# First weight scales made earlier in a three-layer mixture-of-experts and attention kernel: sums turned in held banks, a shared first norm, twelve extra products

### What does this kernel compute?

```python
x = x + 0.5 * ffn(layernorm(x), Wg, routing_bias, W1, W2, W3, Ws1, Ws2, Ws3)
x = x + attention(layernorm(x), W_qkv, W_out)      # 16 heads of 64, causal, softmax
x = x + 0.5 * ffn(layernorm(x), ...)               # the same weights

def ffn(x):                                        # E = 8 experts, K = 4 chosen, H = 341
    gate = x @ Wg.T + routing_bias
    weights = softmax(gate where among the top 4 of its row) * mask
    out = swiglu(x, Ws1, Ws2, Ws3)                 # the shared expert
    eo = swiglu(x, W1[e], W2[e], W3[e])            # each expert e over all rows
    return out + sum over e of eo * weights[e]
def swiglu(u, w1, w2, w3):
    h = u @ w1.T; v = u @ w2.T
    return (sigmoid(h) * h * v) @ w3.T
```

### What was edited?

- The transpose and the product that turn and spread the first group's sums no longer take banks of their own. They write beside the weights that lie in two banks of the shared expert, in columns from 384 on, once those banks have been read by `copy_weights`, and signal by semaphores of their own.
- Of the four tiles of the first layer norm ScalarE scales two and VectorE two.
- Twelve 128x128 products of the identity with itself (`warm`), which nothing reads, are issued on TensorE: eleven after the transpose of the gate weights, one after the first norm's transposes.
- `PREPARE` turns the first group's sums at another place and one more transpose later; the orders of all engines are drawn anew over their whole length. In the first letters of TensorE's list the second native tile (N) now stands behind the gather and the spread (G, S) and ahead of the split hidden tiles (h); on ScalarE it now stands behind the first measure (M) and four splits (P). VectorE's list ends with eleven steps that it has no work for (l).

```diff
--- before.py
+++ after.py
@@ -72,9 +72,9 @@
 NU = len(UNITS)
 
 SCORED = {0: ([3], [0, 1]), 2: ([1], [2]), 3: ([2, 0], [3, 4])}
-
-
 SCORED_AT = {0: [0], 2: [2, 3]}
+
+
 HALVES = [[0, 1, 2], [3, 4]]
 SUMMED = HEAD + 1
 SEGS = []
@@ -96,9 +96,10 @@
 DOWN_LAG = 4
 
 NATIVE = 2
-
-
-PREPARE = {-3: "t0 u0", -2: "c0 m0 m1", -1: "v0", 1: "u1 g0 t1 m2", 2: "s0 p0 q0 t3 p1 q1 m3 v1 g1", 3: "r0",
+WARMING = 12
+
+
+PREPARE = {-3: "t0 u0", -2: "c0 m0 m1", 1: "u1 t1 g0 m2 v0", 2: "s0 p0 q0 t3 p1 q1 m3 v1 g1", 3: "r0",
            4: "t2 s1 u2 v2 p2 q2 v3", 5: "r1 r2 u3 m5", 6: "q3 p3", 7: "m4", 8: "g2 r3", 9: "s2",
            10: "t4 p4 u4 v4 q4 m6 t5", 11: "m7 r4", 12: "v6 m8 p5 u5 q5", 13: "v5 g3", 14: "s3 r5 u7",
            15: "u6 t6 q6 p6", 16: "q7", 17: "t7 p7", 18: "v7 r6", 19: "u8 q8", 20: "t8 p8", 21: "r7 v8 r8"}
@@ -212,10 +213,10 @@
     def gather(self, g):
 
         assert all(n in self.measured for n in GROUPS[g])
-        self.add("gather_max", g=g, added=dict(self.added), use=self.bank())
+        self.add("gather_max", g=g, added=dict(self.added), use=self.bank() if g else self.turned[0][0])
 
     def spread(self, g):
-        self.add("spread_max", g=g, use=self.bank())
+        self.add("spread_max", g=g, use=self.bank() if g else self.turned[0][1])
         self.add("scale_units", g=g)
         if g == 0:
             while self.unscaled:
@@ -601,6 +602,8 @@
         for w in range(CHUNKS):
             self.add("load_attention_weight", w=w)
         norm = self.prologue(*layers[0], 0, 0)
+        for _ in range(WARMING):
+            self.add("warm", bank=self.free[-2])
         next(norm)
         self.prepare(-3)
         next(norm)
@@ -687,45 +690,46 @@
     "S": "spread_max", "U": "scale_units", "A": "measure_attention", "W": "split_attention_weight",
     "N": "native_hidden", "O": "multiply_native", "C": "copy_weights", "Q": "split_gate_weights",
     "B": "gate_weights", "R": "range_gather", "X": "range_scale", "Y": "sum_columns", "H": "last_hidden",
-    "L": "load_expert", "D": "store", "E": "share"}
+    "L": "load_expert", "D": "store", "E": "share", "F": "warm"}
 
 ORDER = {
     "gpsimd": (
-        "nLLLLLLLsLLfEEssssssssssEsssnsEssssWWWssfssssWWWsssnssWWsssYsssbspbppbnbpspppbsbspysbpppubbpspssbppp"
...
+        "LLnLLLLssssfELssELLsssEssssnssssssEWssWWWsssWWssssnWWsssfsssssbspYbbppnbppsppbbssppybssppubpbsppsbpp"
...
     ),
     "tensor": (
-        "BTTzTTNgGNSTTTGhhSTThTTdThhdhdhGddShTTTTddhhddTTdhGdhShddTTTTdddhRhTdTXhdzhTdTdhhdTddghhhdhddhhhdhdd"
...
+        "BFFFFFFFFFFFTTzFNTGTTSgNhhTGSTTTTThTddhhdhhGddShTTTddTdhhddTTdGhhShddTTTddTdhRhTdTXhhdzTdThhdTddghdh"
...
     ),
     "scalar": (
-        "lBCzNNMMMPPPPMrsPhhsssPPhPPsPhhPPMMhhsMhPPPsssAAPhhPsssAhhAAhAAssPPPAAPhhsPlhPsQshzPssPPhhZWPsWWhhsh"
...
+        "lBCzNMMMPPPPNPMshrhsPPPhsPPPPhsshMMhhsMhPPPssAAhAsPhssPhAshhAAAssPPPAPAhhsPlPhhsssQzPPPhZhssPWWhsWhh"
...
     ),
     "vector": (
-        "nMMzgGrSUPPPOOPPjGhhSUPPhPPMMMhPPPhchGhSUhPPPcMMMMhhPPcGhShhUnPPPchRPPhXhPhczPhPhPccPghhhrjQhhchhhcn"
...
+        "nlMMzGSgPPPPUOOrhPGjShPPUhPPPPPhhMMMchGhSUhPPPMMMMchPcPhGhShhUnPPPchRPPhXhhPcPzhPPchQgrPhchhjhchhhhc"
...
     ),
 }
 
@@ -885,6 +889,8 @@
         rstd_made = signal("rstd_made")
         w_top_made = signal("w_top_made")
         var_made = signal("var_made")
+        more_xn_made = signal("more_xn_made")
+        first_gathered, first_spread = signal("first_gathered"), signal("first_spread")
         eps_made = signal("eps_made")
         xn_made = signal("xn_made")
         shift_made = signal("shift_made")
@@ -946,6 +952,7 @@
             ahead_by = ps[:, pairs:pairs + NT * E * E].rearrange("p (t i j) -> p t i j", t=NT, i=E)
             return by_expert(NT * E), ahead_by, by_expert(pairs + NT * E * E)
 
+        beside = lambda g: 0 if g else 3 * P
         kind_of = lambda c: w_scale[:, c // 2:c // 2 + 1]
 
         def raw_free(q, s):
@@ -1052,6 +1059,7 @@
                     q.wait_ge(var_made, s["i"] + 1)
                     q.wait_ge(consts_made, consts)
                     q.wait_ge(xn_made, s["i"])
+                    q.wait_ge(more_xn_made, min(s["i"], 1))
                     pool.tensor_scalar(neg_mean[:, :], moments[:, :, 0], -1.0, None, ALU.mult)
                     pool.tensor_scalar(var_eps[:, :], moments[:, :, 1], LN_EPS, X_SCALE ** -2, ALU.add, ALU.mult
                                        ).then_inc(eps_made)
@@ -1159,7 +1167,10 @@
 
             for s in in_turn(steps, "tensor"):
                 kind = s["kind"]
-                if kind == "gate_weights":
+                if kind == "warm":
+                    q.wait_ge(consts_made, consts)
+                    pe.matmul(psum[s["bank"]][:, 0:P], ident[:, :], ident[:, :], start=True, stop=True)
+                elif kind == "gate_weights":
                     use = s["use"]
                     q.wait_ge(consts_made, consts)
                     q.wait_ge(small_in, 32)
@@ -1169,17 +1180,23 @@
                     for by, count in s["added"].items():
                         if count:
                             q.wait_ge(measured[by], count)
-                    bank_free(use)
-                    pe.transpose(psum[use.bank][0:5 * len(GROUPS[g]), 0:P], greatest[g][:, :], ident[:, :]
-                                 ).then_inc(filled[use.bank])
+                    if g:
+                        bank_free(use)
+                    else:
+                        q.wait_ge(drained[use.bank], use.n + 1)
+                    pe.transpose(psum[use.bank][0:5 * len(GROUPS[g]), beside(g):beside(g) + P], greatest[g][:, :], ident[:, :]
+                                 ).then_inc(filled[use.bank] if g else first_gathered)
                 elif kind == "spread_max":
                     g, use = s["g"], s["use"]
                     kinds = 5 * len(GROUPS[g])
                     q.wait_ge(greatest_made, g + 1)
                     q.wait_ge(more_made, more)
-                    bank_free(use)
-                    pe.matmul(psum[use.bank][:, 0:kinds], ones[0:kinds, :], spread[g][:, :], start=True, stop=True
-                              ).then_inc(filled[use.bank])
+                    if g:
+                        bank_free(use)
+                    else:
+                        q.wait_ge(drained[use.bank], use.n + 1)
+                    pe.matmul(psum[use.bank][:, beside(g):beside(g) + kinds], ones[0:kinds, :], spread[g][:, :], start=True,
+                              stop=True).then_inc(filled[use.bank] if g else first_spread)
                 elif kind == "turn_weights":
                     n, k, use = s["n"], s["k"], s["use"]
                     i = n % RAWS
@@ -1208,6 +1225,7 @@
                 elif kind == "norm_turn":
                     use = s["s"].use
                     q.wait_ge(xn_made, s["i"] + 1)
+                    q.wait_ge(more_xn_made, 1)
                     bank_free(use)
                     for t in range(NT):
                         turn = pe.transpose(psum[use.bank][:, t * P:(t + 1) * P], xn[:, t, :], ident[:, :])
@@ -1404,7 +1422,7 @@
                         q.wait_ge(x_low, left.n)
                     elif isinstance(left, Use):
                         q.wait_ge(filled[left.bank], left.f + 1)
-                    for t in range(NT):
+                    for t in range(NT if s["i"] else NT // 2):
                         done = act.activation(xn[:, t, :], xs[:, b * NT + t, :], ACT.Identity, bias=xn_shift[:, t:t + 1],
                                               scale=rstd[:, t:t + 1])
                     done.then_inc(xn_made)
@@ -1558,20 +1576,36 @@
                 if kind == "gather_max":
                     g, use = s["g"], s["use"]
                     kinds = 5 * len(GROUPS[g])
-                    q.wait_ge(filled[use.bank], use.f + 1)
-                    v.tensor_reduce(greatest_of[g][:, :], psum[use.bank][0:kinds, 0:P], AX.X, ALU.max
-                                    ).then_inc(drained[use.bank])
-                    q.wait_ge(drained[use.bank], use.n + use.d)
+                    if g:
+                        q.wait_ge(filled[use.bank], use.f + 1)
+                    else:
+                        q.wait_ge(first_gathered, 1)
+                    made = v.tensor_reduce(greatest_of[g][:, :], psum[use.bank][0:kinds, beside(g):beside(g) + P], AX.X,
+                                           ALU.max)
+                    if g:
+                        made.then_inc(drained[use.bank])
+                        q.wait_ge(drained[use.bank], use.n + use.d)
+                    else:
+                        chained(made)
+                        chain()
                     v.tensor_scalar(spread[g][:, :], ident[0:kinds, 0:kinds], greatest_of[g][:, 0:1], 1 / HALF_SCALE,
                                     ALU.mult, ALU.mult).then_inc(greatest_made)
                 elif kind == "spread_max":
                     g, use = s["g"], s["use"]
                     pw, e = power[g], len(GROUPS[g])
```

(60 more changed lines are left out.)

### What did one profiled run look like?

The page is one execution under the profiler, slowest core; times in us unless marked ns, Lnnn a source line. Parts: engine busy times, 40 slices in busy tenths (PEclk is TensorE's granted clock), DMA queues, the critical chain, the costliest instruction groups (busy, mean ns, idle before and its releaser), DMA issues.

```text
span 650.3 us, 20977 instructions
## 1 busy us (share of the span) xinstructions
PE 633.4 (97%) x7846; PEld 416.7 (64%) x7846; DVE 591.8 (91%) x1653; ACT 565.4 (87%) x1110; POOL 498.4 (77%) x617
## 2 busy tenths in 40 slices
PE   5799999999999999999999999999999999999997
PEld 3477665656676566667657566756666667666566
DVE  4798889999999999999999999999999998888777
ACT  4999997999999999999989999998999996574654
POOL 4245695789999688899958899997799997664545
PEclk9899999999999999999999999999999999999999
DMA  7900000477889368779857898772789886100000
GB/s 204 276 8 1 2 2 2 82 135 119 143 120 159 66 110 130 129 138 134 130 73 101 125 157 137 123 152 42 127 132 151 135 140 98 35 18 2 17 2 18
DMA packets 226489, 62.97 MB, mean 97 GB/s; under 512 B 213202, under 2 KB 225620, under 8 KB 226388
## 3 DMA queue, kind: packets, MB, share of 16 engines
q1 hardware_dynamic: 226388, 61.64, 55.3%
HBM read 7.87 MB, written 1.05 MB: 14 GB/s over the span
## 4 chain that ended last, share of the span: by engine, by line
PE 92%; ACT 2%; DVE 2%; DMA 2%; issue 1%; SPq 0%; POOL 0%; DVEq 0%
PE bank L1156 27%; PE bank L1158 25%; PE bank L1157 25%; PE bank L1326 9%; PE bank L1289 5%; DMA pT<-paired 2%; PE bank L1191 1%; DVE probs L1802 1%; PE bank L1238 0%; PE bank L1194 0%; DVE glu L1715 0%; ACT qh L1397 0%; PE bank L1213 0%; DVE glu L1710 0%; DVE xs L1741 0%
## 5 line engine op out<-in xcount | busy, mean ns | idle before, releaser
L1119 POOL TENSOR_TENSOR glul<-glu,gluh 128x512 f16<-128x512 f32 x191 | 219.0, 1162 | 82.0 <-ACT gluh L1493 81.4
L1123 POOL TENSOR_TENSOR paired<-probs,paired 128x512 f16<-128x512 f32 x160 | 184.4, 1163 | 21.6 <-ACT paired L1518 20.0
L1472 ACT ACTIVATE glu<-bank,tanh_scale 128x512 f32<-128x512 f32 x167 | 112.3, 680 | 37.3 <-PE bank L1158 36.1
L1510 ACT ACTIVATE probs<-probs,exp_bias 128x128 f32<-128x128 f32 (+3 forms) x256 | 129.2, 552 | 2.6 <-POOL exp_bias L1131 2.6
L1802 DVE CUSTOM_DVE_ANT_0 probs<-bank,causal,score_scale 128x128 f32<-128x128 f32 (+3 forms) x256 | 126.3, 546 | 3.4 <-PE bank L1326 2.0
L1493 ACT ACTIVATE gluh<-glu 128x512 f16<-128x512 f32 x191 | 113.9, 621 | 16.6 <-DVE glu L1715 16.3
L1710 DVE SCALAR_TENSOR_TENSOR glu<-glu,bank 128x512 f32<-128x512 f32 x167 | 113.6, 680 | 13.8 <-ACT glu L1472 13.4
L1156 PE MATMUL bank<-w3h,gluh 128*128 128x128 f16 x708 | 124.7, 219 | 0.1
L1158 PE MATMUL bank<-w3h,glul 128*128 128x128 f16 x708 | 124.6, 219 | 0.0
L1157 PE MATMUL bank<-w3l,gluh 128*128 128x128 f16 x708 | 124.6, 219 | 0.0
L1715 DVE SCALAR_TENSOR_TENSOR glu<-glu,bank 128x512 f32<-128x512 f32 x167 | 114.8, 687 | 5.8
(11 more groups left out here) (244 smaller groups left out, 1605.0 us busy)
## 6 DMA issues: line engine op xcount, KB each, us to landing
pT<-paired SPq DMA_TRANSPOSE x160, 3.3
attention_raw<-in_L_attn_W_qkv SPq DMA_DIRECT2D x6, 256.0 KB, 5.5
xs<-in_L_attn_inputs SPq DMA_DIRECT2D x4, 256.0 KB, 4.3
vh<-in_L_ffn_W SPq DMA_DIRECT2D x6, 128.0 KB
pT<-in_L_ffn_W SPq DMA_DIRECT2D x6, 128.0 KB
out<-xs SPq DMA_DIRECT2D x3, 256.0 KB, 2.5
raw_more<-in_L_ffn_W SPq DMA_DIRECT2D x4, 128.0 KB
attention_raw<-in_L_attn_W_out SPq DMA_DIRECT2D x2, 256.0 KB, 6.5
```

The costliest lines, as they stand in the source:

```text
L1119: pool.tensor_tensor(glul[pair][:, :], g[:, :], gluh[pair][:, :], ALU.subtract).then_inc(glu_low)
L1123: pool.tensor_tensor(paired[n % PAIRED][:, 1, :], probs[n % PROBS][:, :], paired[n % PAIRED][:, 0, :], ALU.subtract).then_inc(probs_low)
L1472: act.activation(g[:, :], psum[b1.bank][:, :], ACT.Tanh, scale=tanh_scale[:, j:j + 1]).then_inc(tanh_made)
L1510: e = act.activation(pr[:, at:at + (qt + 1) * P], pr[:, at:at + (qt + 1) * P], ACT.Exp, bias=exp_bias[:, gp % 2, qt, head:head + 1], scale ...
```

### How fast was the old version?

| | |
|---|---|
| median of 3 runs | 652.08 us (651.74 to 652.24) |
| profiled execution | 652.0 us, span 650.3 us |
| TensorE (PE) busy | 633.4 us, 97% |
| VectorE (DVE) busy | 591.8 us, 91% |
| ScalarE (ACT) busy | 565.4 us, 87% |
| GpSimd (POOL) busy | 498.4 us, 77% |
| TensorE granted clock, mean | 0.997 |
| first transpose on TensorE, of the gate weights (L1166) | at 4.46 us, 0.24 us long, behind 4.5 us of waiting for a load |
| first norm's four tiles on ScalarE (L1408) | from 6.93 us, 1.65 us together |
| spread of the first group's greatest sums on TensorE (L1181) | at 16.11 us |

### Faster or slower?

About level: a run takes 0.38% less time than it did.

The changed kernel takes 649.72 us (median of 5 executions, 649.10 to 650.29) against 652.08 us before. The ratio is 0.9962, with a 95% interval of 0.9951 to 0.9973: faster by 2.4 us, 0.38%.

A forecast was written before the change was run, and what follows sets the result against it. TensorE, busy 97% of the span, was taken as the bound. 3.4 us (2.56 idle plus about 0.8 norm) plus 1.2 from the clock, less about 1 for waits, left 3.6: 652.1 - 3.6 = 648.5 us, range 646.3 to 651.3.

The forecast's parts named there:

- The front: Start of the kernel: over earlier, it should end the whole kernel earlier by about as much, 3.6 us net.
- an earlier first hidden tile: TensorE's first split hidden tile, at 22.00 us before: ScalarE's idle time and norm saving were taken as 3.4 us.
- ScalarE's idle time for the second native product: At the front ScalarE's first measure and splits stand behind that product; the 2.56 us idle was to be gained.
- the norm on two engines: First norm at the front: ScalarE's 1.65 us becomes about 0.85, so the transposes start about 0.8 us earlier.
- the clock that no longer drops: TensorE from 20 to 24 us: the granted clock, only 0.71 before, no longer drops, which gives 1.2 us more.
- what the front gives back: TensorE around 20 us: redrawn orders and fuller banks make it wait, losing about 1 us again.
- the sizes ahead of it: Front: twelve products of 0.2 us each fit the 2.4 us weight wait; sums turned about 11.3 us, scales about 4 us earlier.
- what the products do: TensorE at the front: the twelve added products may speed what follows; no size was given.
- a risk: Middle of the kernel: redrawn orders open new gaps of some 5 us, giving 653.5 us; slower had chance 0.06.
- The other side: Strongest way to be slower: VectorE and ScalarE 91% and 87% busy, new mid-kernel gaps, 653.5 us; slower 0.06.

### Why was the prediction right in direction and range, and where its steps missed?

The prediction was 648.5 us, 3.6 us faster, in a range of 646.3 to 651.3. The kernel went from 652.08 to 649.72 us, 2.4 us faster.

**The main cause.** The 2.4 us are the sum of two gains. About 0.9 us come from the new front: that far the changed kernel's trace is ahead of the trace before from 100 to 140 us. It gains this only with the twelve products, which bring TensorE to full clock from 8.8 us on, instead of 14.8 us without them: without the products that lead was -0.6 us, and the changed kernel took 653.44 us, ratio 1.0012 to the kernel before. About 1.4 us appear between 140 and 150 us, where a wait of 1.24 us for a transposed transfer is gone. The products alone, put into the kernel before, gain that part: ratio 0.9981 (0.9972 to 0.9990), 1.2 us, all of it between 140 and 150 us. With the old orders back from 104 us on the changed kernel keeps its gain within the intervals, ratio 0.9966 (0.9954 to 0.9979) against 0.9962. The two profiled executions differ by 0.4 us at 640 us, which these intervals cannot tell from nothing, so no gain of the orders redrawn behind that point is shown.

**Luck in the number.** The front was to give 3.6 us and gave 0.9, which alone would be about 651.2 us, just inside the range. What brought the time near the forecast are the 1.4 us at 140 us, for which the forecast had no term.

**Right in size, in part for another reason: an earlier first hidden tile.** The prediction added ScalarE's idle time for the second native product, 2.56 us, and 0.8 us from the norm on two engines, to 3.4 us. The first split hidden tile came at 18.55 instead of 22.00 us, 3.45 earlier. ScalarE's splits started 2.33 us earlier, at 15.40 instead of 17.73 us. The norm gave nothing, as said below. The other 1.1 us came with VectorE's order, which the prediction did not have: its fourth split, which the tile waits for, stood behind the native products' multiplication of 1.4 us and now stands ahead of it, and it started at 17.84 instead of 21.28 us. With the second native product put back ahead of the splits in ScalarE's list alone, the tile started at 22.48 us and the kernel took 652.70 us, all of the gain gone. So ScalarE's order is needed, and the earlier sums without it are not enough; VectorE's order was not put back by itself.

**Right: the clock that no longer drops.** The prediction gave 1.2 us. In the kernel before the first eight products of the hidden tiles took 3.24 us from 22.00 us on, most of them 0.43 us apart instead of 0.21, about 1.5 us more than at full clock, at a granted clock of 0.50. After the change the clock of that stretch was 1.00 in the profiled execution. In the profiled executions it does not drop there without the products either, where TensorE's idle time ahead of the tiles is 1.24 us, and it drops to 0.50 with the products alone in the kernel before, where the idle time is 3.4 us. So what goes with the kept clock is the shorter idle time, and not the products. The lead over the kernel before was 3.60 us at 24 us. Only three of the five executions after the change had a mean clock of 0.999 or more; the other two had 0.997, as before, and were 0.3 us or more slower.

**Mis-sized: what the front gives back.** The prediction took off 1 us for waits around 20 us. The lead fell from 3.60 us to 0.85 us at 100 us, 2.75 in all. TensorE waited 1.90 us at 21.7 to 23.6 us for the second group's spread. That spread needs a reduction on VectorE, which ran only at 23.02 us, behind 3.3 us of other steps that VectorE had taken one after another from 19.72 us on. Another spread cost 0.67 us at 37 us. From 16 to 36 us ScalarE was busy 19.50 us and VectorE 18.65, before 19.41 and 16.32. With these two so full, a tile that starts early on TensorE mostly moves the wait; that is an argument from these rows, no run freed one of them.

**Failed: the sizes ahead of it.** The twelve products were to take 0.2 us each, from a 0.24 us row, and fit in the 2.4 us wait for the first weights. Each is two records of 0.21 us, so eleven took 4.72 us, and the first weights were turned at 9.16 instead of 7.11 us. That row was of a different shape, an 8x8 transpose of one record. The Trainium skill, in FP8 and Floating Point Precision, TensorE Precision Notes, says that true float32 takes four passes through the array; 4 x 128 columns at 1.2 GHz is an estimate of 0.43 us for one product, and the trace agrees with 2 x 0.21. For the same reason the norm on two engines was worth nothing: its tiles were ready at 7.87 us and were turned only at 9.76. And the first group's sums were turned at 13.22 instead of 11.3 us, so the scales came 2.0 us earlier (VectorE's reciprocal at 15.15 instead of 17.14 us) and not 4.

**Missed: what the products do.** The prediction said only that they may speed what follows. They delay the weights by 2 us and still pay 1.5 us at the front. Without them TensorE ran at half speed until 14.8 us, and the first native tile took 3.75 us instead of 1.95. The Trainium skill, in TensorE: Matmul & The Clock Gate, What's actually happening, says that "the default state is throttled, and activity releases the throttle"; the traces agree for the products as they are: the first record of full clock is at 8.8 us with them and at 14.8 us without. Cut to 8 columns, they took 4.86 us instead of 4.72, and the six turns behind them took 1.38 us instead of 0.75; the changed kernel with these took 654.01 us, 4.3 us more than with the full ones.

**Missed: the gain at 140 us.** More than half of the measured gain lies where the prediction named only a risk. In the kernel before a 16 KB fetch of instructions began at 141.3 us, 2.9 us behind the start of the issue of a transposed transfer; that transfer landed only after 4.95 us, and TensorE waited 1.24 us for it. The products add 24 matmuls and 24 weight loads to TensorE's stream, and the fetch then starts at 139.2 us, 0.75 us behind the start of the same issue; the transfer lands after 3.7 us, 0.05 us before TensorE needs it. The Trainium skill, in Runtime: NRT & Kernel Launch, Instruction fetch mechanics, says that the sequencer refills its buffer in 16 KiB blocks of 256 instructions by DMA; 48 more instructions are about a fifth of a block, and the fetches of this queue stood some 10 us apart, an estimate of 2 us, which the trace agrees with. That the gain does not come from the products' columns or from the clock is shown: with 8-column products in the kernel before, the turns of the weights behind them ran at half speed and the front was 2.24 us late, and yet 1.28 us were gained between 140 and 150 us. What both kinds share are the 48 added instructions, and also the time that they occupy TensorE (4.7 and 4.9 us), which was not varied. That the fetch delays the transfer is the reading of the traces: in the kernel before 50 of the 67 transposed transfers with a fetch starting within 3 us landed after more than 4.0 us, 6 of the 134 others. The fetch was not moved by itself. It is also a matter of chance: the redrawn orders from 115 us on, put into the kernel before, avoided the wait at 143 us, although the transfer landed as late (4.75 us), met two others at 303 and 432 us, and came out at a ratio of 1.0002.

**The other side**, new gaps of 5 us from the redrawn orders, did not come: from 300 to 600 us TensorE was busy 299.75 us, as before 299.82.

### What carries over to other kernels?

A list of steps that each engine runs in order hides its costs in what stands behind a wait: moving one native product behind the splits on ScalarE was worth 3 us, but a front where ScalarE and VectorE are full gave back three quarters of a 3.6 us lead. Size an added operation from a row of the same type and shape, and where products are added for TensorE's clock, look in the trace at how fast the work behind them runs: here it ran at full speed behind the full ones and at half speed behind the 8-column ones. Where a change of 0.4% is judged, look at the lead along the whole trace; here more than half of it was one transfer that lands in time since an instruction fetch falls at another place of it, which the next change can undo.

### What did the runs show of the hardware that was not expected?

- A float32 product of 128x128 with 8 columns occupies TensorE as long as one with 128 columns while it runs at half speed: 22 records took 4.86 us and 4.72 us.
- The same kernel is granted the clock differently from one execution to the next. Without the twelve products, five executions with a mean clock of 0.999 or more took 649.99 to 652.46 us and seven with 0.997 or less took 653.00 to 654.35; with 8-column products in their place, five with 1.000 took 652.26 to 652.88 and six with 0.997 took 654.01 to 654.64; the kernel before had 0.997 or less in all of the 35 executions beside the first of these.
- A transposed transfer lands late when a 16 KB instruction fetch starts while it is under way: in the kernel before, 50 of 67 with a fetch within 3 us of the start of their issue landed after more than 4.0 us, against 6 of 134 others (median 3.23 us). The five that TensorE waited 0.5 to 1.24 us for in the cases above landed after 4.5 to 4.95 us. A fetch in the first microsecond made the issue longer (2.36 us instead of 1.24) and the landing less late (3.7 us).
